# Low parts of the expert weights: one VectorE pass in place of a scaling and a GpSimd subtraction

**Profile.** The page is one execution under the profiler, slowest core; times in us unless marked ns, Lnnn a source line. Parts: engine busy times, 40 slices in busy tenths (PEclk is TensorE's granted clock), DMA queues, the critical chain, the costliest instruction groups (busy, mean ns, idle before and its releaser), DMA issues.

```text
span 955.9 us, 22646 instructions
## 1 busy us (share of the span) xinstructions
PE 892.1 (93%) x6795; PEld 793.9 (83%) x6796; DVE 653.5 (68%) x1369; ACT 626.7 (66%) x1120; POOL 351.6 (37%) x261
## 2 busy tenths in 40 slices
PE   0689999999999999999998999999999999999993
PEld 0579988988888888889887878888888888888883
DVE  5867879899899998998998765554444444444441
ACT  5677777777777777778775566565556655655660
POOL 4401233344533533435334362563223322322332
PEclk9989999999999999999998999999999999999997
DMA  6965766686667666865763779546333433333352
GB/s 238 243 250 214 266 222 220 225 302 239 219 250 272 251 221 231 291 248 207 262 227 131 236 193 321 152 84 148 49 51 52 55 47 56 49 51 50 52 77 29
DMA packets 114207, 166.90 MB, mean 175 GB/s; under 512 B 62752, under 2 KB 102240, under 8 KB 106336
## 3 DMA queue, kind: packets, MB, share of 16 engines
q1 hardware_dynamic: 91568, 139.81, 43.9%
q0 software_dynamic: 13440, 18.36, 11.5%
q10 hardware_dynamic: 9136, 7.91, 2.5%
HBM read 112.13 MB, written 43.70 MB: 163 GB/s over the span
## 4 chain that ended last, share of the span: by engine, by line
PE 69%; DVE 10%; ACT 8%; issue 8%; DMA 2%; SPq 1%; ACTq 1%; POOL 0%; DVEq 0%; POOLq 0%
PE h_ps L515 18%; PE y_ps L534 17%; PE acc_ps L1444 17%; PE acc_ps L1449 9%; PE tr_ps L1429 7%; DVE adj_tiles L1140 3%; ACT inc_hi L936 3%; ACT mask L924 3%; DVE inc_lo L1155 2%; DVE second L1272 1%; PE lg_ps L1473 1%; DVE stats L1108 1%; ACT w_junk L984 1%; PE ep_ps L1464 1%; DMA x_t<-expert_rows 1%
## 5 line engine op out<-in xcount | busy, mean ns | idle before, releaser
L1444 PE MATMUL acc_ps<-cur,inc_hi 128*128 128x512 f32 x1024 | 374.9, 403 | 5.0 <-DVE inc_lo L1155 5.0
L1449 PE MATMUL acc_ps<-cur,inc_lo 128*128 128x256 f32 x1024 | 294.1, 292 | 15.9 <-DVE inc_lo L1155 15.8
L571 ACT ACTIVATE h_f<-h_ps,b_scaled,relu_scale 128x256 f32<-128x256 f32 x288 | 141.9, 559 | 141.6 <-PE h_ps L515 140.6
L1444 PEld LDWEIGHTS acc_ps<-cur,inc_hi 128*128 128x128 f32 x1024 | 196.7, 192 | 45.5 <-DVE inc_lo L1155 6.7
L1449 PEld LDWEIGHTS acc_ps<-cur,inc_lo 128*128 128x128 f32 x1024 | 197.6, 193 | 19.9 <-DVE inc_lo L1155 18.4
L1140 DVE SCALAR_TENSOR_TENSOR adj_tiles<-mask,rinv,adj_tiles 128x1024 f32<-128x1024 uint8 x128 | 203.5, 1590 | 0.0
L515 PE MATMUL h_ps<-x_t,w_resident 128*128 128x256 f16 x1728 | 194.6, 273 | 1.0 <-DMA x_t<-expert_rows 1.0
L1155 DVE TENSOR_TENSOR inc_lo<-tr_ps,inc_hi 128x1024 fp32r<-128x1024 f32 x128 | 155.8, 1217 | 56.7 <-ACT inc_hi L936 56.5
L534 PE MATMUL y_ps<-w_resident,h_hl 128*128 x1728 | 194.4, 273 | 0.0
L515 PEld LDWEIGHTS h_ps<-x_t,w_resident 128*128 x1728 | 168.5, 98 | 21.3 <-issue 1.4
L534 PEld LDWEIGHTS y_ps<-w_resident,h_hl 128*128 128x128 f16 x1728 | 168.7, 98 | 19.9
(11 more groups left out here) (159 smaller groups left out, 596.6 us busy)
## 6 DMA issues: line engine op xcount, KB each, us to landing
adj_tiles<-in_adj_dram SPq DMA_DIRECT2D x32, 2048.0 KB, 8.2
w_in<-in_L_ffn_w_dram SPq DMA_DIRECT2D x16, 1024.0 KB, 10.7
split_weights<-w_parts SPq DMA_DIRECT2D x14, 1024.0 KB, 8.0
w_resident<-split_weights SPq DMA_DIRECT2D x7, 2048.0 KB, 10.8
x_in<-in_x_dram SPq DMA_DIRECT2D x8, 512.0 KB, 4.9
tok<-in_x_dram SPq DMA_DIRECT2D x32, 128.0 KB, 7.9
out_dram<-tok ACTq DMA_DIRECT2D x32, 128.0 KB, 1.8
rows<-token_inputs SPq DMA_DIRECT2D x7, 514.0 KB, 8.1
```

The lines of the kernel that those rows point to most:

```text
L571: nc.scalar.activation(h_f[:, f, :], h_ps[:, f, :], ACT.Relu, bias=b1s[:, bass.ds(e, 1), f], scale=ch[:, bass.ds(e, 1)]).then_inc(relu_rea ...
L1444: return nc.tensor.matmul(acc, inc_hi[:, g % 2, j * P:(j + 1) * P], cur[:, jc, :, :].rearrange("p h d -> p (h d)"), start=(jc == 0), stop= ...
L1449: return nc.tensor.matmul(acc[:, 0:D], inc_lo[:, g % 2, j * P:(j + 1) * P], cur[:, jc, 0, :], start=False, stop=False)
```

**Old kernel.**

- time, median of 3 runs: 956.41 us (956.37 to 957.28)
- time of the profiled execution, and its span: 957.77 us, 955.9 us
- busy: PE, DVE, ACT, POOL: 892.1, 653.5, 626.7, 351.6 us
- 150 to 300 us: PE, DVE, ACT, POOL busy: 146.53, 137.77, 112.91, 63.53 us, granted clock 1.00
- 300 to 450 us: the same: 147.56, 137.12, 114.65, 65.75 us, granted clock 1.00
- `incidence` pass of VectorE, 200 to 236 us: 1269 / 1284 / 1922 ns (least, median, longest of 9)

**Reference program.**

```python
def gnn(cur, incidence_m):                      # 4096 x 256, 4096 x 4096
    mask = incidence_m > 0
    head = mask.astype(incidence_m.dtype)
    head = head / jnp.maximum(jnp.sqrt(jnp.sum(head * head, axis=-1, keepdims=True)), EPS)
    inc = incidence_m + head
    return (inc @ cur) / jnp.sum(inc, axis=-1, keepdims=True)

def ffn(flat):                                  # D 256, F 1024, 8 experts, top 2
    gates = jax.nn.softmax(flat @ router_w + router_b, axis=-1)
    top_vals, top_idx = jax.lax.top_k(gates, 2)
    top_vals = top_vals / jnp.sum(top_vals, axis=-1, keepdims=True)
    comb = jnp.einsum('tk,tke->te', top_vals, jax.nn.one_hot(top_idx, 8))
    hidden = jax.nn.relu(jnp.einsum('td,edf->etf', flat, w1) + b1[:, None, :])
    eout = jnp.einsum('etf,efd->etd', hidden, w2) + b2[:, None, :]
    return jnp.einsum('te,etd->td', comb, eout)

x = x + gnn(layernorm(x), adj)
x = x + ffn(layernorm(x))
```

**Patch.** The scale goes into ScalarE's pass for the high part, and `w_in` stays unscaled. The low part is made by VectorE in one pass, weight times scale less high part, and GpSimd has no part in it. Of a pair of halves, the first low part is at group 0 of the odd tile, where the second half was scaled, and the second at group 3 of the odd tile; the scaling at group 3 of the even tile is gone. On the last tile (the last expert) the order is one of its own.

```diff
--- before.py
+++ after.py
@@ -231,7 +231,7 @@
             sem("w_squared"), sem("w_total"), sem("w_rooted"), sem("w_norm_ready"), sem("w_cut_ready"),
             sem("w_scale_ready"))
         w_summed = sem("w_summed")
-        w_hi_ready, w_scaled, w_parted, w_stored = sem("w_hi_ready"), sem("w_scaled"), sem("w_parted"), sem("w_stored")
+        w_hi_ready, w_parted, w_stored = sem("w_hi_ready"), sem("w_parted"), sem("w_stored")
 
 
         st2.close()
@@ -815,14 +815,6 @@
                 nc.gpsimd.tensor_tensor(cur[:, c * XCH:(c + 1) * XCH, 1, :], cur_f[:, c % 2, :, :],
                                         cur32[:, c * XCH:(c + 1) * XCH, 0, :], ALU.subtract).then_inc(cur_ready, 1)
 
-            def split_weights(e, which):
-                n = e * 2 + which
-                for h in range(2):
-                    cols = slice(h * WH, (h + 1) * WH)
-                    wait_apart(pool, w_hi_ready, n * 2 + h + 1)
-                    nc.gpsimd.tensor_tensor(halves_of(e, which, 1)[:, cols], w_in[:, which, cols], halves_of(e, which, 0)[:, cols], ALU.subtract
-                                            ).then_inc(w_parted, 1)
-
             def epilogue(t, u):
 
                 pool.wait_ge(part_ready, t + 1)
@@ -870,12 +862,6 @@
                         scatter_rows(i - 2, 6, 8)
                 if u == 3 and not last and (not is_static(i) or i >= 1):
                     scatter_rows(i - 1, 0, 3)
-                if u == 2:
-                    split_weights(i, 0)
-                if u == 2 and last:
-                    split_weights(i, 1)
-                if u == 0 and (not is_static(i) or i >= 1):
-                    split_weights(i - 1, 1)
 
             tiles_looped(pool, step, 2, 1)
             scatter_rows(NT // 4 - 2, 0, 8)
@@ -993,13 +979,14 @@
             def high_weights(e, which, h):
 
                 n = e * 2 + which
-                act.wait_ge(w_scaled, n * 2 + h + 1)
+                act.wait_ge(w_scale_ready, n + 1)
                 if is_static(e) and e == E - 1:
                     act.wait_ge(transposed, GROUPS * (LATE + 1))
                 elif h == 0:
                     wait(act, w_stored, n * 16)
                 cols = slice(h * WH, (h + 1) * WH)
-                nc.scalar.activation(halves_of(e, which, 0)[:, cols], w_in[:, which, cols], ACT.Copy).then_inc(w_hi_ready, 1)
+                nc.scalar.activation(halves_of(e, which, 0)[:, cols], w_in[:, which, cols], ACT.Copy, scale=w_scale[:, 0:1]
+                                     ).then_inc(w_hi_ready, 1)
 
             def weights(u, i, g):
 
@@ -1013,8 +1000,10 @@
                     if u == 3 and g == 0:
                         high_weights(i, 0, 1)
                         root_weights(i, 1)
-                    if u == 3 and g >= 2:
-                        high_weights(i, 1, g - 2)
+                    if u == 3 and g == 1:
+                        high_weights(i, 1, 0)
+                    if u == 3 and g == 2:
+                        high_weights(i, 1, 1)
                     return
                 if u % 2 == 0 and g >= 2 and (u == 2 or not is_static(i) or i >= 1):
                     e, which = (i, 0) if u == 2 else (i - 1, 1)
@@ -1191,16 +1180,18 @@
 
                 n = e * 2 + which
                 dve.wait_ge(w_rooted, n + 1)
+                wait(dve, w_parted, n * 2)
                 nc.vector.tensor_scalar(w_norm[:, which, bass.ds(expert_of(e), 1)], w_root[:], TINY, None, ALU.max).then_inc(w_norm_ready, 1)
                 nc.vector.tensor_scalar(w_cut[:], w_root[:], TINY, 1.0 / W_TOP, ALU.max, ALU.mult).then_inc(w_cut_ready, 1)
                 dve.wait_ge(w_cut_ready, n + 1)
                 nc.vector.reciprocal(w_scale[:], w_cut[:]).then_inc(w_scale_ready, 1)
 
-            def scale_weights(e, which, h):
-
-                dve.wait_ge(w_scale_ready, e * 2 + which + 1)
-                cols = w_in[:, which, h * WH:(h + 1) * WH]
-                nc.vector.tensor_scalar(cols, cols, w_scale[:, 0:1], None, ALU.mult).then_inc(w_scaled, 1)
+            def low_weights(e, which, h):
+
+                dve.wait_ge(w_hi_ready, (e * 2 + which) * 2 + h + 1)
+                cols = slice(h * WH, (h + 1) * WH)
+                nc.vector.scalar_tensor_tensor(halves_of(e, which, 1)[:, cols], w_in[:, which, cols], w_scale[:, 0:1],
+                                               halves_of(e, which, 0)[:, cols], ALU.mult, ALU.subtract).then_inc(w_parted, 1)
 
             def router(t, u):
                 dve.wait_ge(logits_psum, t + 1)
@@ -1342,7 +1333,7 @@
                         continue
                     if g == 0:
                         if u == 3 or (u == 1 and (not is_static(i) or i >= 1)):
-                            scale_weights(i if u == 3 else i - 1, 0 if u == 3 else 1, 1)
+                            low_weights(i if u == 3 else i - 1, 0 if u == 3 else 1, 0)
                         incidence(t, u, 2)
                         if behind(3):
                             if u == 3 and (not is_static(i) or i >= 1):
@@ -1356,6 +1347,9 @@
                         if ahead(1):
                             head_scale(t + 1, u + 1)
                         moments(t - 1)
+                        if u == 3 and is_static(i) and i == NT // 4 - 1:
+                            low_weights(i, 0, 1)
+                            weight_scale(i, 1)
                     if g == 2:
                         if ahead(1):
                             head_scale2(t + 1, u + 1)
@@ -1367,17 +1361,17 @@
                         if u == 2:
                             weight_scale(i, 0)
                         if u == 3 and is_static(i) and i == NT // 4 - 1:
-                            weight_scale(i, 1)
-                            scale_weights(i, 1, 0)
-                            scale_weights(i, 1, 1)
+                            low_weights(i, 1, 0)
                         if u == 0:
                             weight_scale(i - 1, 1)
                     if g == 3:
-                        if u % 2 == 0:
-                            scale_weights(i if u == 2 else i - 1, 0 if u == 2 else 1, 0)
                         if ahead(1):
                             incidence(t + 1, u + 1, 1)
                         normalise(t - 1, u - 1)
+                        if u == 3 and is_static(i) and i == NT // 4 - 1:
+                            low_weights(i, 1, 1)
+                        elif u == 3 or (u == 1 and (not is_static(i) or i >= 1)):
+                            low_weights(i if u == 3 else i - 1, 0 if u == 3 else 1, 1)
                     batches(u, g, i)
 
             tiles_looped(dve, step, 2, 1)
```

**Estimate beforehand.** The prediction took TensorE to bound the first 560 us, idle only for waits on VectorE's `inc_lo`. It summed 956.4 - 5.5 - 4.5 + 1.0 to about 947.4 us, between 943.0 and 953.0.

**Effect.** Run time went down by 1.8%.

The kernel after takes 940.38 us, median of 4 runs (938.72 to 940.79), against 956.85 us (956.37 to 957.30) for the kernel before on the same chip: ratio 0.9824, interval 0.9811 to 0.9837. The span of the profiled execution went from 955.9 to 938.7 us, by 17.2 us.

What follows compares the result with a forecast made beforehand.

Steps and rivals of the forecast that it cites:

- TensorE's waits follow GpSimd's subtraction: First 560 us: TensorE's waits on `inc_lo` come from VectorE passes stalled beside GpSimd's subtraction; removing its 32 passes removes most.
- the price of the waits: First 560 us: TensorE's idle time in waits on `inc_lo`, about 12 us, is the most that relieving VectorE can give.
- The first term: Steady part, 150 to 450 us: the 5.8 us of waits on `inc_lo` go nearly whole, counted as 5.5 us saved.
- The second term: Around the routing tables and last tile, 450 to 560 us: 5.9 us of waits shrink by 4 to 5, counted 4.5.
- The allowance of 1 us for new waits: End of the odd tiles, where the second pass of each pair moves: 1 us of new waits in all.
- the 1.23 that was forecast: VectorE's new two-input pass on the weights: 1226 ns, from the same shape and types, replacing a scaling of 745 ns.
- The forecast's way to the other side: Full odd tiles: 1.2 us passes delay `inc_lo` by 0.9 us in some 14, half the stalls return, about 963 us; slower 0.07.

**Why the prediction was right in direction and too small.**

The main cause is that GpSimd's subtraction held up passes of VectorE that ran beside it. With the change in place and only a GpSimd subtraction of the same size put back, its result unused, the kernel took 956.96 us, as before the change (956.46); with GpSimd writing zeros there instead, 939.76 us; and the kernel before, with zeros written in place of the subtraction and nothing else changed, 937.46 us. An incidence pass of VectorE (the pass that adds the head term to a group) takes 1.28 us and took up to 4.4 us beside the subtraction; TensorE, which bounds the first stage, then waited for the low part behind it.

Point by point:

- The forecast said that TensorE's waits follow GpSimd's subtraction and go with it. That was right. It rested on timelines laid side by side, and three runs bear it out.
- The step that failed is the price of the waits: the forecast took TensorE's idle time as what they cost, 5.8 us in the steady part and 5.9 us and more behind it, and so held about 12 us to be the most that could be won. The profiled execution became 17.2 us shorter.
- The first term, 5.5 us of the steady part, was read from the matmul queue's idle time. Over 20 tiles the matmul records show 6.3 us of waits on VectorE, the weight-load queue 10.5 us, and the time won there was 10.3 us. With the subtraction put back the weight-load queue waits 10.5 us and the tiles take 11.3 us longer than in the kernel after; with the scaling put back, 3.1 and 3.4 us. The matmul records show 7.9 and 0.8 us there. On its page "Perfetto Trace Analysis", section "Tensor Engine Instruction (MATMUL, LD_WEIGHTS)", the Trainium skill says that the end of a TensorE instruction is an estimate from its size. The trace agrees in so far as the same 2087 matmuls, at a granted clock of 1.00, were recorded as busy for 313.66 us before and 309.62 after: 4.0 us of the time lost stood there as work. The tiles themselves had a nearer price before the change was made: two of four took 17.01 and 16.37 us where the other two took 15.48 and 15.34, about 2.5 us in four tiles, 12 to 13 in 20.
- The second term, 4 to 5 us around the routing tables and the last tile, came out at 7.4 us. The idle time there shrank by 3.9 us, about as forecast. Of the other 3.5 us, about 2.5 is TensorE's clock by an estimate from its windows: in waits of 2.74 and 2.30 us the granted clock fell to 0.50, and the forecast priced the waits alone. One of these falls is left after the change. The place was half wrong: the tile beside the routing tables won 5.3 us, the last tile 0.5.
- The allowance of 1 us for new waits was not needed in the steady part: between 60 and 530 us the matmuls of the kernel after wait for nothing that the profile names. The new pass takes 1.28 us, near the 1.23 that was forecast, and fits into VectorE's slack. In the last tile a wait of 2.77 us stands where 2.30 stood: there ScalarE is idle 4.94 us for the scale of the last weights and makes the high part late. With zeros written by GpSimd and the old order kept, the last tile took 17.35 us against 19.44.
- The forecast's way to the other side, that passes of 1.2 us would overfill the odd tiles, did not happen, but the room is small. With the scaling in place put back on VectorE, 0.74 us more for each half, the kernel took 947.40 us. So the one pass in place of two is part of what let the move to VectorE keep the gain; how much of that is VectorE's time and how much ScalarE's wait for the scaling, that run does not part.

What stays open: the first tiles ended 0.6 us later in the profiled execution of the kernel after, and no run was made on the order of the last tile.

**What to carry to other kernels.**

Before work is given to an idle GpSimd, look at what VectorE runs beside it: two subtractions of 2.1 us each on GpSimd lengthened one pass of VectorE by 3.1 us, while writes that kept GpSimd busy nearly as long (342.0 against 351.6 us in the run) cost the kernel nothing. Price a stall of TensorE by the time from one tile to the next, or by the weight-load queue, which came within 1 us of the time lost in three kernels here, and not by the idle time of the matmul queue alone, which missed by 2.6 to 4 us. Where a wait brings a lower granted clock, add the slow stretch to the wait.

**What was not expected of the hardware.**

- The exclusion works in both directions: GpSimd's subtraction takes 2.15 us alone and 3.14 us where it met an incidence pass that had begun before it (220.41 to 222.11 us, kernel before):

```profile
220.98 3.14 POOL L823 TENSOR_TENSOR w_parts<-w_in,w_parts 128x1024 f16<-128x1024 f32 x1
```

- Between two subtractions that follow each other a waiting VectorE pass may get its turn or not. In the kernel before, a pass that began 0.9 us after the first ended only behind the second, 4.41 us long. Beside the pair recorded from 513.53 to 518.14 us two passes of VectorE on one row of 128 columns took 2.10 us each (0.26 and 0.28 in the kernel after), the second ending 0.15 us behind the pair. What decides it, no run here shows.
- The hold does not depend on how much data VectorE's pass has: a compare of 32 columns took 1.22 us in place of 0.19 beside the subtraction above.
- GpSimd's writes left a two-input pass alone (1.28 us) but held a one-input f32 pass from SBUF to SBUF (1.13 us in place of 0.41).
